# Row blocks of the routed layers in a ring of five, issued ahead of the weights, and the gating multiply one block earlier

### What is the reference?

```python
logits = x_flat @ Wr                                  # L0f
w, ind = jax.lax.top_k(logits, K)
w = jax.nn.softmax(w, axis=-1)
...
h = jax.nn.gelu(x_flat @ W1e + b1e, approximate=False)
y = h @ W2e + b2e
return (acc + ce[:, None] * y, None)
...
a = jnp.einsum('th,eih->eti', hf, w1)                 # L2f
g = jnp.einsum('th,eih->eti', hf, w3)
eo = jnp.einsum('eti,ehi->eth', jax.nn.silu(a) * g, w2)
out = jnp.einsum('eth,te->th', eo, cw)
return hidden_states + out.reshape(B, S, H)
```

### What was edited?

The tiles of block rows form a ring of five in rooms 4 and 5 of the arena, where they were a ring of three in room 5. SyncE loads the rows of the first three blocks ahead of the loop, and in turn j issues the rows of block j+3 and then the weights of block j. A load of rows waits for the transpose and the copy of the block that held its buffer five blocks earlier. In the layers with a block map the first three weight loads are issued after the experts of the blocks are known, before the wait for the rows' addresses. In the gated layer VectorE multiplies block 0 ahead of the loop and block j+1 in turn j, before it gives out block j. The rotary attention is not touched by the diff.

```diff
@@ routed_experts @@
                 "block_row block_expert gap gap_exp total prob denominator first base "
-                "xs_0 xs_1 xs_2 home xT_ps xT_ready up_ps gate_ps activated hidden_ready down_ps y_ready "
+                "xs_0 xs_1 xs_2 xs_3 xs_4 home xT_ps xT_ready up_ps gate_ps activated hidden_ready down_ps y_ready "
...
     if twice:
         r = signals(c, NORM)
     following = unit_norm(c, 1)
-    loaded, back = (s.xs_0, s.xs_1, s.xs_2), (s.back_0, s.back_1, s.back_2, s.back_3)
+    loaded, back = (s.xs_0, s.xs_1, s.xs_2, s.xs_3, s.xs_4), (s.back_0, s.back_1, s.back_2, s.back_3)
     ROW, PER = D + 1, 2
     BLOCKS = E if capped else TOP2_BLOCKS
     chunks, width = (I2C, IC) if gated else (HC, P)
@@ -1255,7 +1255,7 @@
     rows = lambda k: c.arena[:, k * NT * ROW:(k + 1) * NT * ROW].rearrange("p (t f) -> p t f", f=ROW)
     scratch = lambda at, size: c.arena[:, 2 * NT * ROW + at:2 * NT * ROW + at + size]
     upto = scratch(0, (NT + 1) * E).rearrange("p (t e) -> p t e", e=E)
-    xs = lambda j: c.room(5)[:, (j % 3) * PER * ROW:(j % 3 + 1) * PER * ROW].rearrange("p (k f) -> p k f", f=ROW)
+    xs = lambda j: c.room(4, 2)[:, (j % 5) * PER * ROW:(j % 5 + 1) * PER * ROW].rearrange("p (k f) -> p k f", f=ROW)
     xT = lambda j: c.room(6)[:, (j % 2) * 512:(j % 2) * 512 + PER * P]
     hidden = lambda j: c.room(7 + j % 2)[0:width].rearrange("p (j n) -> p j n", j=chunks)
     act_buf = lambda m: c.room(9)[0:width, (m % 2) * 512:(m % 2 + 1) * 512]
@@ -1280,23 +1280,30 @@
                 elif j >= SLOTS:
                     c.load_expert(sp, n, j)
 
+            def row_of_block(j):
+                return None if capped else sp.value_load(c.block_row[0:1, j:j + 1], min_val=0, max_val=E * NT * P)
+
+            def load_rows(j, at):
+                if j >= 5:
+
+                    sp.wait_ge(s.xT_ps, j - 4)
+                    sp.wait_ge(s.home, j - 4)
+                block_rows = slots_dram[PER * P * j:PER * P * (j + 1)] if capped else \
+                    slots_dram[bass.DynSlice(at, PER * P)]
+                sp.dma_start(xs(j), block_rows.rearrange("(k p) f -> p k f", p=P)).then_inc(loaded[j % 5], 16)
+
             if not capped:
-                sp.wait_ge(s.block_row, 1)
                 sp.wait_ge(s.block_expert, 1)
                 for j in range(SLOTS):
                     load_routed(j)
+                sp.wait_ge(s.block_row, 1)
+            first = [row_of_block(j) for j in range(3)]
             sp.wait_ge(c.scattered, c.scattered_before[n] + 16 * NT * top)
+            for j in range(3):
+                load_rows(j, first[j])
             for j in range(BLOCKS):
-                if j >= 3:
-
-                    sp.wait_ge(s.xT_ps, j - 2)
-                    sp.wait_ge(s.home, j - 2)
-                if capped:
-                    block_rows = slots_dram[PER * P * j:PER * P * (j + 1)]
-                else:
-                    at = sp.value_load(c.block_row[0:1, j:j + 1], min_val=0, max_val=E * NT * P)
-                    block_rows = slots_dram[bass.DynSlice(at, PER * P)]
-                sp.dma_start(xs(j), block_rows.rearrange("(k p) f -> p k f", p=P)).then_inc(loaded[j % 3], 16)
+                if j + 3 < BLOCKS:
+                    load_rows(j + 3, row_of_block(j + 3))
                 if j >= SLOTS:
                     load_routed(j)
             for j in range(BLOCKS - 4, BLOCKS):
@@ -1330,7 +1337,7 @@
                 pe.matmul(ranks, c.w("not_before"), T[:, own(q), 3], start=False, stop=True).then_inc(s.rank_ps, 1)
 
             def turn_slots(j):
-                pe.wait_ge(loaded[j % 3], 16 * (j // 3 + 1))
+                pe.wait_ge(loaded[j % 5], 16 * (j // 5 + 1))
                 if j >= 2:
                     pe.wait_ge(s.xT_ready, j - 1)
                 for b in range(PER):
@@ -1577,7 +1584,7 @@
                     v.tensor_tensor(c.x[:], c.x[:], c.h[:], ALU.add).then_inc(s.base, 1)
 
             def take_slots(j):
-                v.wait_ge(loaded[j % 3], 16 * (j // 3 + 1))
+                v.wait_ge(loaded[j % 5], 16 * (j // 5 + 1))
                 v.tensor_copy(c.home[:, PER * j:PER * j + PER], xs(j)[:, :, D]).then_inc(s.home, 1)
                 v.wait_ge(s.xT_ps, j + 1)
                 if j >= 2:
@@ -1632,11 +1639,13 @@
             weigh()
             take_slots(0)
             take_slots(1)
+            if gated:
+                hide(0)
             for j in range(BLOCKS):
                 if j + 2 < BLOCKS:
                     take_slots(j + 2)
-                if gated:
-                    hide(j)
+                if gated and j + 1 < BLOCKS:
+                    hide(j + 1)
                 give(j)
             v.wait_ge(s.prob, 1)
             if twice:
```

### What does the profiler show before the change?

One profiled execution on the slowest core, in us unless ns is written; L12 is line 12 of the kernel. 1 busy time (PEld: TensorE's weight loads), 2 busy tenths in 40 slices (PEclk: granted clock), 3 DMA queues, 4 the chain that ended last, 5 costly groups with the idle time before them and its releaser, 6 DMA issues. The chain is left out here.

```text
span 1839.5 us, 35674 instructions
## 1 busy us (share of the span) xinstructions
PE 1208.3 (66%) x14040; PEld 917.2 (50%) x14040; DVE 1063.5 (58%) x2911; ACT 625.8 (34%) x1479; POOL 666.7 (36%) x729
## 2 busy tenths in 40 slices
PE   7973358648888597545676323578728856756788
PEld 5653347536767455432445323467615626344556
DVE  4879412167999578436675665232269954355673
ACT  2541123226666463115452100111114433332443
POOL 3436534324455354431331226222233341413420
PEclk9985579969999898676776555799968765656788
DMA  8800145430000190120001101344310000000000
GB/s 261 119 1 3 42 129 170 136 106 3 2 3 3 30 160 2 61 75 0 1 1 24 24 1 35 112 139 134 102 46 1 2 1 1 1 2 1 1 2 24
DMA packets 74059, 90.19 MB, mean 49 GB/s; under 512 B 5823, under 2 KB 61186, under 8 KB 73248
## 3 DMA queue, kind: packets, MB, share of 16 engines
q1 hardware_dynamic: 67872, 77.94, 16.8%
q0 software_dynamic: 6016, 9.93, 1.6%
HBM read 57.60 MB, written 32.69 MB: 49 GB/s over the span
## 5 line engine op out<-in xcount | busy, mean ns | idle before, releaser
L846 POOL TENSOR_TENSOR arena<-arena,small 128x1024 f32<-128x1024 f32 x96 | 184.4, 1927 | 155.1 <-ACT arena L704 91.1
L394 POOL TENSOR_SCALAR var_eps<-moments 128x1 f32<-128x1 f32 (+1 forms) x136 | 33.7, 248 | 401.7 <-DVE moments L387 401.7
L606 PE MATMUL ps<-arena,q 64*64 64x512 f32 x768 | 129.2, 747 | 59.5 <-issue 20.7
L755 ACT ACTIVATE arena<-arena 128x1024 f32<-128x1024 f32 x92 | 97.3, 1058 | 179.8 <-DVE arena L920 130.7
L616 PEld LDWEIGHTS ps<-small,arena 128*128 128x128 f32 x736 | 99.2, 164 | 81.1 <-ACT arena L755 47.9
L616 PE MATMUL ps<-small,arena 128*128 128x128 f32 x736 | 120.8, 318 | 23.4 <-ACT arena L755 21.7
L628 PE MATMUL ps<-vx,arena 128*64 128x18 f32 x3072 | 126.5, 228 | 2.7 <-issue 2.0
L628 PEld LDWEIGHTS ps<-vx,arena 128*64 128x64 f32 x3072 | 116.5, 160 | 22.9 <-issue 18.8
L795 ACT COPY arena<-ps 128x512 f32<-128x512 f32 x192 | 104.4, 587 | 51.5 <-PE ps L616 50.7
L1848 POOL TENSOR_TENSOR arena<-arena 128x512 f32<-128x512 f32 x64 | 79.9, 1280 | 104.6 <-DVE arena L1866 104.6
L396 POOL TENSOR_TENSOR rstd<-var_eps,minus_half 128x1 f32<-128x1 f32 (+1 forms) x136 | 105.5, 775 | 11.3
(11 more groups left out here) (324 smaller groups left out, 2806.2 us busy)
## 6 DMA issues: line engine op xcount, KB each, us to landing
expert_ring<-L2f_in SPq DMA_DIRECT2D x23, 704.0 KB
expert_ring<-L0f_in SPq DMA_DIRECT2D x23, 578.0 KB, 3.9
slots_L0f<-blank SPq DMA_DIRECT2D x1, 8385.0 KB, 48.3
slots_L2f<-blank SPq DMA_DIRECT2D x1, 8385.0 KB, 49.6
small<-small_in SPq DMA_DIRECT2D x1, 4231.5 KB, 19.1
expert_ring<-L1f_in SPq DMA_DIRECT2D x8, 512.0 KB
arena<-slots_L0f SPq DMA_DIRECT2D x23, 129.0 KB
arena<-slots_L2f SPq DMA_DIRECT2D x23, 129.0 KB
```

The source lines that it names most:

```text
L606: last = pe.matmul(c.ps[part(b), m], c.q[part(m), at:at + S], kx(t)[part(m), b * 512:(b + 1) * 512], start=True, stop=True)
L755: act.activation(buf(k), buf(k), ACT.Relu if sparse else ACT.Exp, scale=exp_scale).then_inc(s.probs_ready, 1)
L846: g.tensor_tensor(kx(t).rearrange("p (b h k) -> p b h k", b=2, k=S), bcast(of_tile, 2, HEADS // 2), bcast(bcast(c.w("head_of_row"), 2, S), ...
```

### How long did it take before?

| | us |
|---|---|
| median of three runs | 1845.75 (1843.77 to 1859.02) |
| the profiled execution, its own time | 1841.25 |
| its span in the trace | 1839.5 |
| mean granted clock of TensorE over the span | 0.775 |
| TensorE matmul busy, whole span | 1208.3 (66%) |
| stretch 245 to 375 (blocks of L0f and the way home) | TensorE 93.4 of 130, clock 0.92, 147 GB/s |
| stretch 740 to 800 (L1f) | TensorE 39.9 of 60, clock 0.76, 84 GB/s |
| stretch 1168 to 1343 (blocks of L2f) | TensorE 133.7 of 175, clock 0.96, 117 GB/s |
| weights of one block, L0f | 578 KB, median 3.9 from issue to landing |
| weights of one block, L2f | 704 KB |
| weight loads of the gated up projection (L1350) | shortest 172 ns, median 177, longest 311 |

### What was predicted before the run?

TensorE's waits bound the routed block loops: for the multiply in L2f, for rows in L0f. Gains of 27 (L2f), 6 (L0f) and 1 (L1f) made 34 us off 1845.75: predicted 1811 us, range 1801 to 1826.

### What happened to the run time?

The edit saved 2.6% of the run time.

The changed kernel takes 1799.12 us (median of four runs, 1795.71 to 1807.08), the kernel before 1847.28 us over its four runs by then. The ratio is 0.9739 with a 95% interval of 0.9702 to 0.9777: 48.2 us less, where 34 were forecast from 1845.75, and 1.9 us under the lower end of the range. The profiled execution took 1798.92 us, its span is 1797.1 us.

What follows compares the result with a forecast made beforehand.

Steps and rivals of the forecast that it cites:

- The step that failed: In L2f, moving the gating multiply beside the down projection takes away 29.9 us of TensorE waits in 22 blocks.
- the weight ring looked tight: In L2f, 704 KB of weights ready in 5.5 us against some 5.7 us available; so 27 of 30 us counted.
- the one gate: In L2f, the multiply follows a copy waiting for a transpose queued behind the down projection; 1.38 us idle per block.
- The rows three blocks ahead: Earlier row loads end L0f's 17.7 us of later row waits; gain 5 to 6 us there, 1 us in L1f.
- the wait would mostly pass to the weights: In L0f, weights land hardly 0.5 us before the transpose; 11 pairs of blocks at 0.5 us give 5 to 6 us.
- The way to a slower kernel: Denser L2f matmuls lose the granted clock; blocks last 9.8 us, kernel about 1905 us; slower by over 1%: chance 0.02.
- the L2f term: In L2f, the gain from the multiply taken one block earlier, counted as 27 of 30 us.

### Why the kernel became faster by more than forecast

**The main cause** is the place of the gating multiply in VectorE's program. With that move alone the kernel took 1815.48 us instead of 1847.71, and L2f became 32.7 us shorter. Before, each of 22 up projections waited for a multiply whose inputs had been ready during the down projection, but which stood behind two VectorE instructions that wait for TensorE work at or behind it: the give-out of the previous block and the copy of transposed rows. With the multiply ahead of the copies alone a block still took 6.66 us, with the give-out behind the multiply 6.89, with both passed 5.46, against 7.07 before. The Trainium skill says in "PSUM — Partial Sum Buffer", section "Engine vs sequencer instructions", that the queues of VectorE, ScalarE and GpSimd are strictly first in, first out. By that rule each wait at the head holds all behind it, and both reorderings (6.66 and 6.89 us) agree.

**The step that failed is the size of this term.** That the multiply moved beside the down projection and freed TensorE was right. But the prediction took the 29.9 us of TensorE's waits for the multiply, called them 30, and counted 27 of them for L2f; the stage gave 37.5. Three errors lie in it.
- It took TensorE's idle time per block, 1.38 us, as the gain. The block fell from 7.07 to 5.46 us, 1.61, which would be 35.4 us in 22 turns; from the start of the first up projection to that of the last it was 34.0. The reason is that the records of matmuls overlap. Timeline before, and then after, of the two transposes and the first matmul of the next up projection:

```profile
1188.06 0.38 PE L1337 MATMUL ps<-small,arena 128*128 128x128 f32 x2
...
1189.80 0.17 PEld L1350 LDWEIGHTS ps<-arena,expert_ring 128*112 128x112 f32 x1 [1.59 <-issue]
1189.83 0.44 PE L1350 MATMUL ps<-arena,expert_ring 128*112 128x256 f32 x1 [1.38 <-DVE arena L1596]
```

```profile
1177.70 0.38 PE L1344 MATMUL ps<-small,arena 128*128 128x128 f32 x2
...
1177.92 0.38 PE L1357 MATMUL ps<-arena,expert_ring 128*112 128x256 f32 x1
```

  Without the wait the up projection starts 0.22 us after the transposes, while their record still runs to 0.38. Idle time is counted from the end of that record and so leaves out 0.16 us a block. The up projection itself fell from 3.68 to 3.62 us. Together 1.38 + 0.16 + 0.06 are the 1.61, to rounding. The profile had a hint of this: the weight loads of that line were idle for longer than its matmuls, 34.4 us against 29.9 (waits of the kernel before, 1165 to 1345; total us, times, longest).

```profile
PEld ps L1350 <- issue: 34.4, 22, 1.6
...
PE ps L1369 <- DVE arena L1596: 1.7, 1, 1.7
```

  The second line is a wait for the multiply that the sum left out: it belongs to the last down projection. From the first transpose to the last down projection the stretch fell from 165.5 to 128.4 us: TensorE's idle time in it fell from 32.2 to 0.1, its busy time from 133.3 to 128.3. The 0.4 us that are left to the 37.5 lie between the last scatter and the first transpose. The view of stretches, before and then after (behind the length, TensorE's busy time comes first):

```profile
1168.10:1333.60 165.50, 133.32 (x782) 113.63 (x782) 46.38 (x114) 27.46 (x46) 42.80 (x44) 0.98 0.37 118
```

```profile
1165.90:1294.30 128.40, 128.32 (x781) 112.66 (x782) 50.33 (x114) 27.46 (x46) 41.03 (x43) 0.98 0.48 151
```

- It took 3 us off because the weight ring looked tight, with 4.75 us for 704 KB estimated. Those loads landed in 4.2 us (the median of the 7 of 23 whose landing the trace shows), and the up projections waited 0.5 us for them in the whole stage. Nothing had to be taken off.
- It named the copy of the transposed rows as the one gate. It is one of two, and the first to come is the give-out. The forecast time did not suffer by that, as the change passes both, but that is luck: a reader who had only moved the multiply ahead of the copy would have got 9.0 us of the 37.5.

**The rows three blocks ahead** were to give 5 to 6 us in L0f and 1 us in L1f. In the two profiles it is 6.4 and 1.0; alone, with the multiply put back, they gave 7.1 and 2.4, and 14.1 us in the medians (1833.61 us). That the wait would mostly pass to the weights held: waits for rows of 17.7 us became waits for weights of 14.7 us, and of 9.8 us with the ring and the issue alone. The forecast took shorter waits for the whole gain, and that the size fits so well is in part luck. The view of stretches from the first transpose to the last down projection of L0f, before, after, and with the ring and the issue alone:

```profile
245.90:357.40 111.50, 93.08 (x597) 83.92 (x598) 21.95 (x68) 38.65 (x92) 41.12 (x43) 0.97 0.49 152
```

```profile
250.70:357.30 106.60, 91.29 (x597) 82.75 (x598) 18.93 (x68) 38.54 (x92) 41.03 (x43) 0.98 0.53 158
```

```profile
243.50:347.10 103.60, 93.53 (x598) 83.32 (x598) 18.80 (x68) 38.65 (x92) 41.15 (x43) 0.97 0.54 162
```

TensorE's idle time, the length less the busy time, fell from 18.4 us to 15.3 in the changed kernel and to 10.1 with the ring alone, though both have the same code in L0f. Of the 6.4 us, 3.1 are such idle time, 1.8 are busy time, and 1.5 come from the first transpose, which followed the start of the last scatter after 6.2 us instead of 7.7; that distance is 5.4 to 8.5 us over the six profiles, with 7.7 and 5.4 among those with the old issue, so it says nothing on the change.

Two things were left out of the sum. In L2f the ring is worth 4.8 us, but only once the multiply is out of the way: with the multiply moved and the old issue, TensorE waited for rows seven times besides the long first wait. And behind a wait for rows in L0f the granted clock could fall. Before, one lasted 1.99 us, and the up projection behind it took 3.50 us instead of 1.89. Timeline of the kernel before, and the view of stretches around it (granted clock third from the end):

```profile
260.12 0.56 PE L1337 MATMUL ps<-small,arena 128*128 128x128 f32 x2 [1.99 <-DMA arena<-slots_L0f]
...
260.46 3.50 PE L1358 MATMUL ps<-arena,expert_ring 128*128 128x256 f32 x8
```

```profile
257.00:260.00 3.00, 1.13 (x11) 0.94 (x9) 0.42 (x1) 0.22 (x1) 1.54 (x2) 1.00 0.75 256
260.00:264.00 4.00, 3.88 (x12) 3.24 (x13) 0.66 (x2) 0.84 (x2) 1.31 (x2) 0.57 0.70 216
```

The clock was still 1.00, the 2.4 GHz level, while TensorE idled, and 0.57 on the mean afterwards, mostly at the 1.2 GHz level. Behind the first two blocks such slow up projections of L0f (2.5 us and more) came one to three times in each of the four profiles with the old issue, where the stage took 119.2 to 125.6 us, and not once in the two with the new, at 112.1 and 112.8. This bears on the stage's length beyond the waits themselves. Between the profile before, with one such block, and that of the multiply ahead of the copies, with three, L0f is 6.4 us longer; TensorE's busy time from the first transpose to the last down projection grew by 4.0 us of it (93.1 to 97.1), at a clock of 0.97 and 0.93. That the wait for rows lets the clock fall was not tested apart: waits for weights of up to 1.8 us in the changed kernel passed without such a block. The Trainium skill describes a fall of this kind in "TensorE: Matmul & The Clock Gate", section "HAM oscillation — how this bites in real kernels": waits for a DMA between short batches of matmuls, longer ones than here, let the clock fall again. The trace agrees in part: the clock fell behind one wait of 1.99 us, but most of the waits of about 2 us passed without a fall.

**The way to a slower kernel**, that denser matmuls would lose the granted clock in L2f, did not come. Over the blocks alone it was 0.98 before (1168 to 1334) and 0.98 after (1166 to 1294).

**The sum.** 37.5 + 6.4 + 1.0 = 44.9 us by the stages, 48.2 by the medians. By the medians the multiply alone gave 32.2 and the ring and the issue alone 14.1, 46.3 together; in the stage L2f the two gave 32.7 and 0.5 alone and 37.5 at once. Of the 14.2 us by which the forecast gain fell short of the measured one, 10.5 are the L2f term; the stages of L0f and L1f account for 0.4, and the 3.3 us left are the difference between the medians and the stages of the two profiles, within what the untouched stretches move.

### What carries over to other kernels?

Where a matmul waits for an engine, look at what stands ahead of the instruction it waits for, and take that instruction ahead of all that wait for the work it should overlap; passing one of two such waits brought 8 or 9 us here, passing both 32.7, and 37.5 with the rows issued earlier too. Size the gain by the start-to-start time of a loop turn against the work in it, not by the idle time of the matmuls. And when one wait of a loop goes, ask which load was just in time for the old turn: at 5.46 us a turn, TensorE waited seven times for rows issued behind the weights, at 7.07 us twice, for 0.6 us in all.

### What did the hardware show that was not expected?

- Loads of 704 KB landed in 4.2 us (median) in L2f after, and loads of 578 KB in 3.9 us in L0f before. Scaling 3.9 by the size had given 4.75. In each case the trace shows the landing of 7 of 23 loads, and other traffic ran beside them, so how the time goes with the size is not shown by this.
- The granted clock fell behind some of the 2 us waits and not behind others of the same length, and L0f took 119.2 to 125.6 us in four profiles with the same code in that stage. TensorE's busy time in its blocks was 93.1 us in the first and 97.1 in the last.
- The first 150 us, a part that no kernel here changes, ran at a granted clock of 0.85 to 0.88, and the point where L0f begins to scatter lay 9.6 us apart at most, 194.1 and 203.7.
